# Another order of all steps and another sharing of PSUM in a four-layer graph network

**Profile.** One profiled execution on the slowest core, in us unless ns is written; L12 is line 12 of the kernel. 1 busy time (PEld: TensorE's weight loads), 2 busy tenths in 40 slices (PEclk: granted clock), 3 DMA queues, 4 the chain that ended last, 5 costly groups with the idle time before them and its releaser, 6 DMA issues.

```text
span 3259.0 us, 63047 instructions
## 1 busy us (share of the span) xinstructions
PE 2815.9 (86%) x24192; PEld 1924.6 (59%) x24192; DVE 2408.6 (74%) x5481; ACT 1844.1 (57%) x3926; POOL 438.2 (13%) x462
## 2 busy tenths in 40 slices
PE   4589999999998998998898999889999988889872
PEld 3356666666666666665666666666666666666541
DVE  5467778778777777877877787777778777778743
ACT  4345665556556555655655655565665565556542
POOL 1011111111111111111111111111111111111100
PEclk7799999999999999999999999999999999999986
DMA  6335665565565566566656666655655565665532
GB/s 176 62 72 109 109 114 100 109 111 101 110 108 109 102 109 111 102 108 112 104 101 110 107 104 112 114 95 104 112 109 105 109 110 98 108 111 102 95 74 56
DMA packets 1180723, 340.13 MB, mean 104 GB/s; under 512 B 1114612, under 2 KB 1180424, under 8 KB 1180424
## 3 DMA queue, kind: packets, MB, share of 16 engines
q1 hardware_dynamic: 1180424, 336.11, 56.6%
HBM read 46.57 MB, written 12.58 MB: 18 GB/s over the span
## 4 chain that ended last, share of the span: by engine, by line
PE 35%; DVE 33%; issue 11%; POOL 6%; DMA 5%; ACT 5%; DVEq 3%; SPq 2%; POOLq 0%; ACTq 0%
PE ps L648 26%; POOL L_small L1419 5%; DVE sc L1292 4%; DVE L_small L1035 3%; DVEq L1038 3%; DMA t_lo<-row_a 3%; DVE L_h_l L1261 2%; DVE L_neg_max L1278 2%; PE ps L764 2%; PE ps L675 2%; DVE L_h_l L1174 2%; DVE L_h_l L1139 2%; DVE L_h_l L1159 2%; PE ps L686 2%; DVE m_all L1084 2%
## 5 line engine op out<-in xcount | busy, mean ns | idle before, releaser
L648 PE MATMUL ps<-w_hi,L_ht 128*128 128x384 f16 x3072 | 823.7, 327 | 0.0
L648 PE MATMUL ps<-w_hi,a_ht 128*128 128x384 f16 x2304 | 629.8, 339 | 56.4 <-DMA a_ht<-qk_rows 23.8
L980 ACT ACTIVATE sc<-sc,L_neg_max 128x128 f32<-128x128 f32 x1536 | 474.1, 389 | 95.3 <-DVE L_neg_max L1278 95.3
L648 PE MATMUL ps<-w_lo,L_ht 128*128 128x384 f16 x1536 | 501.5, 326 | 0.0
L1419 POOL TENSOR_TENSOR L_small<-L_small,neg_half 128x2 f32<-128x2 f32 x192 | 182.6, 951 | 2219.6 <-DVE L_small L1350 1363.9
L648 PEld LDWEIGHTS ps<-w_hi,L_ht 128*128 128x128 f16 x3072 | 301.1, 98 | 189.7 <-issue 1.5
L648 PE MATMUL ps<-L_ht,w_hi 128*128 128x256 f16 x2304 | 386.8, 275 | 21.7 <-DMA L_ht<-m_all 12.8
L648 PE MATMUL ps<-w_lo,a_ht 128*128 128x384 f16 x1152 | 390.6, 339 | 0.0
L648 PEld LDWEIGHTS ps<-w_hi,a_ht 128*128 128x128 f16 x2304 | 233.6, 101 | 223.6 <-issue 76.9
L648 PE MATMUL ps<-L_ht,w_lo 128*128 128x256 f16 x1152 | 316.8, 275 | 0.0
L1093 DVE SCALAR_TENSOR_TENSOR qk_rows<-ps,qk_rows 128x384 f16<-128x384 f32 x256 | 130.9, 553 | 192.0 <-ACT qk_rows L900 192.0
(11 more groups left out here) (133 smaller groups left out, 5536.8 us busy)
## 6 DMA issues: line engine op xcount, KB each, us to landing
x<-x SPq DMA_DIRECT2D x32, 384.0 KB, 3.7
adj<-adj SPq DMA_DIRECT2D x96, 128.0 KB, 2.5
out<-x SPq DMA_DIRECT2D x32, 384.0 KB, 2.6
masks<-adj SPq DMA_DIRECT2D x32, 128.0 KB, 2.1
adjt<-adj_t SPq DMA_DIRECT2D x32, 128.0 KB, 2.5
pt_hi<-probs_hi SPq DMA_TRANSPOSE x256, 2.8
pt_lo<-sc SPq DMA_TRANSPOSE x256, 2.8
sc<-weights_t SPq DMA_DIRECT2D x7, 576.0 KB, 4.8
```

Of the source, the lines that this page charges most:

```text
L648: mm = pe.matmul(tile, a(k), b(k), start=(opens and k == 0 and n == 0), stop=(k == C - 1 and n == 2))
L980: e = act.activation(sc[:, b % 2, h, :], sc[:, b % 2, h, :], ACT.Exp, bias=neg_max[kind][:, b, h:h + 1])
```

**Starting point.**

- time, median of 3: 3265.2 us (3262.98 to 3268.84)
- profiled execution: 3260.76 us, span 3259.0 us
- TensorE matmul busy: 2815.9 us (86%)
- VectorE busy: 2408.6 us (74%)
- ScalarE busy: 1844.1 us (57%)
- GpSimd busy: 438.2 us (13%)
- mean share of the 16 DMA engines, transposes' queue: 56.6%
- granted TensorE clock, mean: 0.958

**Reference program.**

```python
x = _layernorm(x + _L0_gnn_ref(x, adj, ...))   # two rounds of: u = h W h^T, exp(u)*adj, normalise, @ (h W_lin), layer norm, relu
x = _layernorm(x + _L1_gnn_ref(x, adj, adj, ...))   # 12-head attention with bias 2*adj
x = _layernorm(x + _L2_gnn_ref(x, adj, ...))   # two rounds of: softmax(h h^T)*adj, normalise, upper@hl + diag*hs + lower@hr, layer norm, relu
x = _layernorm(x + _L3_gnn_ref(x, adj, ...))   # 12-head attention with bias adj
```

**Modification.** PLACES gives other tiles to many jobs, and WALK is another order of the same steps. No function and no instruction of a step is changed; waits are worked out from the two tables. The order of TensorE's own jobs changes little; that of the steps of the other engines changes more.

```diff
 PLACES = {
-    0: "L2.C0 L1.Q L2.S1 L2.hr1 L2.C1 L0.mL0 L0.U0 L0.T0 L0.mL1 L0.H1 L0.C1 L2.hr0 L2.X0",
-    1: "L3.P1 L3.Y L1.S1 L1.V L0.C0 L3.K L3.V",
-    2: "L3.P0 L1.K L2.hs1 L0.mR0 L0.H0 L3.Q L0.mR1 L3.S1 L3.S3 L2.hs0",
-    3: "L2.T0 L2.hl1 L2.X1 L1.S0 L1.S3 L1.S2 L1.P0 L1.P1 L1.Y L0.U1 L3.S0 L2.S0 L2.hl0 L3.S2",
+    0: "L2.T0 L2.S1 L2.X1 L2.C1 L0.mL0 L0.U0 L0.C0 L0.T0 L0.mL1 L0.H1 L2.hl0 L2.X0 L2.C0",
+    1: "L2.hr1 L3.Y L1.S0 L1.V L0.H0 L3.K L0.C1 L2.S0 L2.hr0 L2.hs0 L3.P0",
+    2: "L1.K L2.hs1 L0.mR0 L1.S3 L1.S2 L3.Q L0.mR1 L0.U1 L3.S1 L3.S3",
+    3: "L3.P1 L2.hl1 L1.S1 L1.P0 L1.P1 L1.Y L3.S0 L3.V L3.S2 L1.Q",
 }
...
 WALK = """
-    -L0:masks ---L2:C0 ----L3:V.lo ----L3:S2.add ----L3:S2.max ---L2:C0.ctx ----L3:S2.exp ---L2:C0.stats ----L3:P0
-    ----L3:X2.hi -L0:load ----L3:X3.dhi --L1:Q ----L3:X3.lo ---L2:C0.root ---L2:C0.shift ---L2:C0.norm ----L3:X2.lo
-    --L1:Q.hi ---L2:T0 ----L3:P0.out ---L2:T0.relu ----L3:X2.dhi ---L2:T0.hi --L1:Q.lo ----L3:X3.dlo ----L3:X2.dlo
...
-    ----L3:store -L0:mL0.hi -L0:mR0.lo --L1:X0.hi -L0:mL0.lo ---L2:F.res ---L2:F.stats --L1:V -L0:U0 --L1:S3
-    ---L2:F.root -L0:H0 --L1:X0.lo --L1:X1.dhi --L1:X1.dlo ---L3:load ---L2:F.shift -L0:U0.mask --L1:S3.add
-    --L1:S3.max ---L2:F.norm -L0:U0.add ---L3:I.hi --L1:V.hi ---L3:I.lo -L0:U0.exp -L0:H0.out --L1:S2 -L0:U0.adj
-    --L1:V.lo --L1:S3.exp --L1:X0.dlo --L1:X0.dhi --L1:S2.add --L1:S2.max -L0:C0 --L1:P0 -L0:C0.ctx -L0:C0.stats
...
-    -L0:F.res -L0:F.stats --L2:S0.delta -L0:F.root ---L3:S3.add -L0:F.shift --L2:hl0 ---L3:X0.hi ---L3:X0.lo
-    --L2:hr0.out -L0:F.norm ---L3:X1.dhi ---L3:X0.dhi -L1:I.hi ---L3:S3.max --L2:hl0.out --L2:X0 ---L3:S3.exp
-    --L2:hs0 ---L3:X0.dlo ---L3:S2 --L2:X0.mask --L2:hs0.out ---L3:X3.hi -L1:I.lo -L1:I.d --L2:S0.diag
+    ----L3:X2.dhi -L0:masks ----L3:S3.add ---L2:S0.diag ----L3:S3.max ---L2:C0.ctx ---L2:C0.stats ---L2:C0.root
+    ----L3:S3.exp ----L3:X3.hi ---L2:C0.shift ---L2:C0.norm ---L2:T0 --L1:Q.hi ----L3:X3.dhi ---L2:T0.relu
+    ----L3:X2.lo ----L3:X3.lo ---L2:T0.hi ----L3:X2.dlo --L1:Q.lo ----L3:X3.dlo ---L2:T0.lo --L1:K ----L3:P1
...
+    ---L2:F.res -L0:mL0.lo --L1:V.hi --L1:X0.hi ---L2:F.stats --L1:V.lo --L1:X1.dhi --L1:S3 -L0:U0 --L1:X1.dlo
+    ---L2:F.root ---L2:F.shift --L1:X0.lo ---L2:F.norm -L0:U0.mask ---L3:I.hi ---L3:load --L1:S3.add -L0:H0
+    ---L3:I.lo --L1:S3.max -L0:U0.add --L1:S2 --L1:X0.dlo --L1:S2.add -L0:U0.exp -L0:H0.out --L1:X0.dhi -L0:U0.adj
+    -L0:C0 --L1:S2.max -L0:C0.ctx --L1:P0 --L1:S3.exp -L0:C0.stats --L1:X3.hi -L0:C0.root --L1:S2.exp ---L3:I.d
...
+    -L0:C1.root --L2:S0.exp -L0:C1.apply --L2:hl0 --L2:S0.delta -L0:F.res ---L3:X1.hi --L2:hl0.out --L2:hr0
+    ---L3:S3 --L2:X0 --L2:hr0.out -L0:F.stats ---L3:V.lo ---L3:X1.lo ---L3:S2 -L0:F.root ---L3:X0.dhi -L1:load
+    ---L3:X0.dlo -L0:F.shift ---L3:X1.dhi -L0:F.norm ---L3:S2.add L0:load -L1:I.hi ---L3:X1.dlo ---L3:S2.max
+    --L2:X0.mask -L1:I.lo L0:edges ---L3:S2.exp --L2:hs0 --L2:hs0.out ---L3:X2.hi L0:I.hi --L2:C0 ---L3:P0 -L1:I.d
+    -L1:Q
 """
```

More of the change, by code:

```diff
@@ L97 @@
 WALK = """
-    -L0:masks ---L2:C0 ----L3:V.lo ----L3:S2.add ----L3:S2.max ---L2:C0.ctx ----L3:S2.exp ---L2:C0.stats ----L3:P0
-    ----L3:X2.hi -L0:load ----L3:X3.dhi --L1:Q ----L3:X3.lo ---L2:C0.root ---L2:C0.shift ---L2:C0.norm ----L3:X2.lo
-    --L1:Q.hi ---L2:T0 ----L3:P0.out ---L2:T0.relu ----L3:X2.dhi ---L2:T0.hi --L1:Q.lo ----L3:X3.dlo ----L3:X2.dlo
-    --L1:K ----L3:P1 ---L2:T0.lo ----L3:P1.out --L1:Q.d ---L2:S1 -L0:I.hi ----L3:T.hi ---L2:S1.max ---L2:S1.exp
-    -L0:I.lo ----L3:T.lo ----L3:T.dhi ----L3:T.dlo --L1:K.hi ---L2:hl1 -L0:I.d ---L2:hr1 ---L2:hl1.out
@@ L108 @@
-    ---L2:F.root -L0:H0 --L1:X0.lo --L1:X1.dhi --L1:X1.dlo ---L3:load ---L2:F.shift -L0:U0.mask --L1:S3.add
-    --L1:S3.max ---L2:F.norm -L0:U0.add ---L3:I.hi --L1:V.hi ---L3:I.lo -L0:U0.exp -L0:H0.out --L1:S2 -L0:U0.adj
-    --L1:V.lo --L1:S3.exp --L1:X0.dlo --L1:X0.dhi --L1:S2.add --L1:S2.max -L0:C0 --L1:P0 -L0:C0.ctx -L0:C0.stats
-    --L1:X3.hi --L1:S2.exp -L0:C0.root --L1:X3.lo ---L3:I.d ---L3:Q --L1:X2.hi --L1:X3.dhi -L0:C0.shift --L1:X2.dhi
-    -L0:C0.norm --L1:X3.dlo ---L3:Q.hi -L0:T0 --L1:X2.lo --L1:P0.out ---L3:K -L0:T0.relu -L0:T0.hi ---L3:Q.lo
@@ L113 @@
[L113 to L117, removed]
@@ L118 @@
-    ---L3:X1.dlo --L2:S0 --L2:hr0 -L0:C1.center -L0:C1.root --L2:S0.max -L0:C1.apply ---L3:V.hi --L2:S0.exp
-    -L0:F.res -L0:F.stats --L2:S0.delta -L0:F.root ---L3:S3.add -L0:F.shift --L2:hl0 ---L3:X0.hi ---L3:X0.lo
-    --L2:hr0.out -L0:F.norm ---L3:X1.dhi ---L3:X0.dhi -L1:I.hi ---L3:S3.max --L2:hl0.out --L2:X0 ---L3:S3.exp
-    --L2:hs0 ---L3:X0.dlo ---L3:S2 --L2:X0.mask --L2:hs0.out ---L3:X3.hi -L1:I.lo -L1:I.d --L2:S0.diag
+    ----L3:X2.dhi -L0:masks ----L3:S3.add ---L2:S0.diag ----L3:S3.max ---L2:C0.ctx ---L2:C0.stats ---L2:C0.root
@@ new lines @@
+    ----L3:S3.exp ----L3:X3.hi ---L2:C0.shift ---L2:C0.norm ---L2:T0 --L1:Q.hi ----L3:X3.dhi ---L2:T0.relu
+    ----L3:X2.lo ----L3:X3.lo ---L2:T0.hi ----L3:X2.dlo --L1:Q.lo ----L3:X3.dlo ---L2:T0.lo --L1:K ----L3:P1
+    ----L3:P0.out ---L2:S1 ----L3:P1.out ---L2:hr1 ----L3:T.hi ---L2:hl1 ---L2:S1.max ---L2:S1.exp --L1:Q.d
+    ----L3:T.dhi ----L3:T.lo --L1:K.hi ---L2:hr1.out ----L3:T.dlo ---L2:S1.delta -L0:I.lo ---L2:X1 ----L3:Y
+    --L1:K.lo ---L2:X1.mask ---L2:S1.diag ----L3:Y.res ---L2:hs1 -L0:I.d ---L2:hl1.out --L1:K.d --L1:S0 --L1:S1
@@ new lines @@
+    ----L3:Y.stats ----L3:Y.root ----L3:Y.shift --L1:S0.add --L1:S0.max --L1:S1.add --L1:S1.max ---L2:C1
+    ---L2:hs1.out ----L3:Y.norm -L0:mR0 ----L3:store ---L2:C1.ctx --L1:S1.exp -L0:mL0 ---L2:C1.stats --L1:X1.hi
+    ---L2:C1.center -L0:mR0.hi --L1:V -L0:mR0.lo -L0:mL0.hi --L1:S0.exp --L1:X1.lo ---L2:C1.root ---L2:C1.apply
+    ---L2:F.res -L0:mL0.lo --L1:V.hi --L1:X0.hi ---L2:F.stats --L1:V.lo --L1:X1.dhi --L1:S3 -L0:U0 --L1:X1.dlo
+    ---L2:F.root ---L2:F.shift --L1:X0.lo ---L2:F.norm -L0:U0.mask ---L3:I.hi ---L3:load --L1:S3.add -L0:H0
@@ new lines @@
+    ---L3:I.lo --L1:S3.max -L0:U0.add --L1:S2 --L1:X0.dlo --L1:S2.add -L0:U0.exp -L0:H0.out --L1:X0.dhi -L0:U0.adj
+    -L0:C0 --L1:S2.max -L0:C0.ctx --L1:P0 --L1:S3.exp -L0:C0.stats --L1:X3.hi -L0:C0.root --L1:S2.exp ---L3:I.d
+    -L0:C0.shift --L1:X2.hi -L0:C0.norm --L1:X3.dhi ---L3:Q ---L3:Q.hi --L1:X3.lo --L1:X2.dhi --L1:X2.lo -L0:T0
+    --L1:X3.dlo ---L3:K --L1:X2.dlo ---L3:Q.lo --L1:P0.out -L0:T0.relu --L1:P1 -L0:T0.hi ---L3:Q.d -L0:T0.lo
+    --L1:P1.out -L0:mL1 --L1:T.hi --L1:T.dhi -L0:mR1 --L1:T.lo ---L3:K.hi ---L3:K.lo -L0:mL1.hi -L0:mL1.lo
@@ new lines @@
+    --L1:T.dlo -L0:mR1.hi --L1:Y -L0:mR1.lo --L1:Y.res --L1:Y.stats -L0:U1 --L1:Y.root --L1:Y.shift --L1:Y.norm
+    ---L3:K.d ---L3:S0 -L0:U1.mask -L0:H1 -L0:U1.add ---L3:S0.add -L0:U1.exp --L2:I.hi ---L3:S0.max ---L3:S1
+    -L0:H1.out --L2:I.lo -L0:U1.adj ---L3:S1.add -L0:C1 ---L3:S0.exp ---L3:S1.max ---L3:V -L0:C1.ctx ---L3:X0.hi
+    --L2:I.d --L2:load -L0:C1.stats ---L3:X0.lo ---L3:S1.exp ---L3:V.hi --L2:S0 --L2:S0.max -L0:C1.center
+    -L0:C1.root --L2:S0.exp -L0:C1.apply --L2:hl0 --L2:S0.delta -L0:F.res ---L3:X1.hi --L2:hl0.out --L2:hr0
```

**Effect.** Faster: a run takes 0.55% less time than it did.

The changed kernel takes 3246.24 us (median of five runs, 3242.13 to 3252.64) against 3265.2 us. The ratio is 0.9945, with a 95% interval of 0.993 to 0.996, so it is 0.55% or 19 us faster. Its lines stand one further down in the file (L1419 is now L1420).

A forecast was written before the change was run, and what follows sets the result against it. TensorE was taken to set the time, busy 547.63 of 600 us in the steady stretch. Removed waits less what comes back, 101.7 - 31 x 1.8, gave about 46 us less: 3219 us, range 3165 to 3274.

The forecast's parts named there:

- only idle time can move: Steady stretch: work unchanged, so only TensorE's 8.3 us idle a turn can move, some 260 us in all.
- 55.8 + 31.6 + 14.3 = 101.7 us can go: Tile waits at L0's C0, U1 and L1's Q: new tiles are read earlier, so up to 101.7 us goes.
- 0.3 us for C0 behind its mask chain: L0's C0: as U0 now follows S3, C0 may wait some 0.3 us for its mask chain.
- the T0 waits stay: Two T0 transposes: 105.6 us waiting for C0's norm stays, with only P0 and Q between C0 and T0.
- what comes back: S2 awaiting V.lo, L2's C0 awaiting X0.mask, L0's C0 its mask chain: 1 to 2 us a turn, 1.8 used.
- TensorE's order and work: TensorE's jobs: order stays nearly the same, and the change adds and removes no work.
- the new wait of S2 for V.lo: Tile 3: L3's V now shares it with S2, so S2 must await V.lo.
- The direction: Whole kernel: faster at 0.65, within 0.2% at 0.09, slower at 0.26.
- Filling and draining: Start and end of the kernel: each keeps its length of a bit over three turns.
- The strongest way to the other side: L2's C0: later V.lo and X0.mask delay it over 4 us a turn, outweighing 3.3 saved; about 3290 us.

**Why the prediction was right on the side and wrong on the size.**

The forecast was 46 us less; measured were 19.

**The main cause.** TensorE hardly ever falls to half clock any more. In the kernel before, its granted clock fell to 1.2 GHz just behind the waits at L0's jobs C0 or T0 in 17 of 20 turns of the steady part; in the changed kernel it fell in one of 20, at another place. In the profiled executions TensorE's busy time fell by 21.4 us at the same work, and its idle time rose by 9.2. A turn took 95.71 us before and takes 94.75 after; the turns of the old order that stayed at full clock, in the kernel before and in five variants of it, took 94.5 to 95.0 us. So most of what a turn gained is the clock. L0's chain from L1's V to mL1 did become 2.08 us shorter, part of it by the clock, but other stretches between TensorE's jobs became longer by nearly as much.

What ended it is that TensorE's waits ahead of both jobs became shorter: from 1.83 to 0.61 us at C0 and from 2.03 to 1.09 at T0. For T0 a single move shows it. Between C0 and T0 lies a power pass of GpSimd for the norm; it took 1.34 us while VectorE's pass X3.lo ran beside it, and takes 0.70 us where nothing like that does. In the old order, with C0's tile and V.hi moved already (which by themselves gave nothing), moving X3.lo behind that norm's shift cut the wait at T0 from 2.15 to 1.52 us, the turns at half clock from 12 of 20 to none, and the time from 3262.3 to 3237.6 us. A turn at full clock became only 0.12 us shorter by it (94.99 to 94.87), as the 0.65 us gained up to T0 came back as other waits before U1.

For C0 it is shown less cleanly. With C0 put back behind V.lo, and V.hi and V.lo late again, the changed kernel took 3290.0 instead of 3246.2 us. Half clock came back in ten of 20 turns, but the other ten, at full clock, took 95.66 us instead of 94.70 too; so in the new order this wait costs time of its own.

The gain would have been larger but for the start: the five turns from the third pair on lose 12.7 us, while L3's S0 waits for transposes of the keys.

**Wrong: that only idle time can move.** The prediction took TensorE's busy time as fixed ("the change adds and removes no work; it can only move those 8.3 us a turn") and the granted clock of 0.98 with it. It is the busy time that moved.

**Wrong: adding up the waits for tiles.** The step of the sum that failed is "55.8 + 31.6 + 14.3 = 101.7 us can go": 55.8 us of L0's C0 waiting for V.lo, 31.6 of U1 and 14.3 of L1's Q waiting for their tiles. The waits did go, every one. But each lay inside a longer chain that ends at the same or a later TensorE job, and in the old order that chain did not get shorter. With only those three tiles changed in the old order the kernel took 3270.4 us, not less than before: L0's context jobs waited for the mask chain instead (78.8 us), L2's T0 for the norm that its C0 starts (8.79 us behind C0, as before), and U1's time was lost on the way to C1. TensorE's idle time was not a sum of separate delays that could be taken out; it rose from 443.1 to 452.3 us in a kernel that is faster.

**Mis-sized: 0.3 us for C0 behind its mask chain.** I set it by TensorE's order alone. In the changed kernel C0 waits 0.61 us a turn, and for H0.out and not for the mask chain. In the old order, with V.lo out of the way, it waited 1.66 us for the mask chain, as its exponential stood in ScalarE's queue behind F.norm, I.hi and V.hi.

**Wrong: the chain from C0 to the norm "is as long as before", so that the T0 waits stay.** They fell from 105.6 to 83.1 us. In L0 the chain became 0.68 us shorter. In L2 it became 0.50 us longer: its root pass also fell, from 1.33 to 0.69 us, but the context step began 4.12 us after C0's start instead of 2.96, behind S0.diag and S3.max. And S0.diag itself is slower there (below).

**Mis-sized: what comes back.** I gave 1.8 us a turn, by V.lo in front of S2 and X0.mask in front of L2's C0. The first costs 4.9 us in all, the second does not show among the waits. What did come back I had not listed: waits for the node transposes rose from 8.2 to 57.3 us, for the key transposes from 0.4 to 28.2, for H.out from 0.2 to 30.8. TensorE now reaches L1's Q 1.2 us and L3's Q 0.4 us earlier after the split that feeds their transpose, and Q starts only 3.9 to 4.3 us after that split.

**Right:** TensorE's order and work, the disappearance of the three waits, and the new wait of S2 for V.lo. The direction came out right too, but not for the reason given, so that was luck: the waits that were to give the gain gave none. Filling and draining were to keep their length and became 3.5 and 2.8 us shorter, about half of the 12.2 us between the two profiled executions. The strongest way to the other side, L2's C0 late by over 4 us, did not happen: S0 to C0 grew by 0.69 us, of which 0.33 is a job moved there.

**What stays open.** Filling C0's wait in the kernel before with ten idle matmuls took away nearly all of the half clock behind C0, left it behind T0, and gave about 4.6 us; no kernel filled the wait at T0 in this way. X3.lo was moved in the old order only, and not put back in the changed kernel. The clock's share there rests on the comparison of turns, of which the kernel before has only three at full clock. What the segments from U1 to C1 and from L2's S0 to T0 lost, 2.1 us a turn, was not taken apart.

**What to carry to other kernels.**

Before a wait is counted as gain, look for the next releaser of the same job and for the chain that ends at the next job: if that chain starts before the wait and ends after it, nothing moves. Compare segments between the same jobs of the busy engine, not totals of waits, and sort the turns by granted clock before a gain is put down to a chain: here the busy time fell and the idle time rose, and a shorter wait paid by the clock behind it. Where GpSimd stands in a chain, see what VectorE does at that moment: moving one VectorE pass on two SBUF inputs out of the way, with two other small moves made before, was worth more here (25 us) than the whole new order (19 us).

**What the runs showed of the hardware.**

A GpSimd pass on 128x2 values took 0.69 to 0.70 us alone and 1.33 to 1.34 us beside a VectorE pass with both inputs in SBUF (0.95 us); one on 128x256 took 0.72 us beside passes that read PSUM, 0.99 us with a VectorE pass on two SBUF inputs beside its first part, and 1.33 us with such a pass beside most of it. In these three cases the two passes overlapped by 0.78, 0.41 and 0.75 us and GpSimd's took 0.64, 0.27 and 0.61 us longer. So VectorE's pass holds GpSimd up for nearly as long as they overlap.

It works the other way too. After the change GpSimd's mask products fall beside S0.diag on VectorE, which also reads two SBUF tensors. VectorE and GpSimd in the changed kernel, one turn:

```profile
1618.33 0.28 DVE L1237 SCALAR_TENSOR_TENSOR expu<-L_exp_adj,ident 128x128 f32<-128x128 f32 x1
...
1618.54 0.81 DVE L1237 SCALAR_TENSOR_TENSOR expu<-L_exp_adj,ident 128x128 f32<-128x128 f32 x1
...
1619.28 0.67 DVE L1239 SCALAR_TENSOR_TENSOR L_small<-L_small 128x2 f32<-128x2 f32 x1
...
1618.41 0.79 POOL L1395 TENSOR_TENSOR masks<-adjt,tri_scaled 128x256 f32<-128x256 f32 x1 [5.28 <-DMA adjt<-adj_t]
1619.16 0.78 POOL L1395 TENSOR_TENSOR masks<-masks,tri_scaled 128x256 f32<-128x256 f32 x1
```

The second pass on 128x128 takes 0.81 us where the first takes 0.28, and one on 128x2 takes 0.67 us, a mean of 156 ns in the kernel before. Which of the two engines is held seems to go by which came first; that was not tried by itself.

The Trainium skill, GPSIMD Engine Reference, section "Key points", says that GpSimd shares its SBUF interfaces with VectorE and contends with VectorE instructions "with two SBUF inputs". By that rule the trace agrees: 1.34 against 0.70 us, and the kernel that moved X3.lo shows it with nothing else changed around that pass. The Trainium skill, Perfetto Trace Analysis, section "GPSIMD Engine Instruction", warns that GpSimd's span in a profile is unreliable; here VectorE's next step of the chain, L0's shift, ends 6.14 instead of 6.82 us after C0's start, so the difference is real.

The granted TensorE clock of the changed kernel was 0.969 to 0.970 on the mean in five executions, of the kernel before 0.954 to 0.959 in 25. Where it fell to 1.2 GHz behind the wait at T0, the jobs from T0 to mL1 took 6.20 us instead of 4.75. Over the whole kernel the node matmuls average 339 ns before and 330 after.
